# Group parts stored straight into their tile, counts placed ahead of the turning, empty rows and first weights issued earlier

## The edit

The first row of each group goes straight into `parts2`, and the row of `sums_dram` that holds the part of the group before is read into `parts2` in the same place, once the stores of the groups before have landed. `firsts_dram` and GpSimd's indirect read are gone. On TensorE the hits of chunk c - 1 are counted ahead of turning chunk c. On VectorE `norms(0)` follows `denominators(0)` at once, and the denominators of chunk c + 1 are made in the middle of `norms(c)`, where it waits for ScalarE's square root. ScalarE computes one square root ahead of the passage. The stores of empty rows wait for the first step of `route` only, and the first three tiles' W1 are loaded ahead of the waits for the scatters.

```diff
@@ sync engine @@
                 ge(sp, S["u_stored"], 48 * g)
-                sp.dma_start(firsts_dram[g:g + 1, :], sums[g % 2][0:1, :]).then_inc(S["u_stored"], 16)
+                sp.dma_start(parts2[g:g + 1, 0, :], sums[g % 2][0:1, :]).then_inc(S["u_stored"], 16)
+                sp.dma_start(parts2[g:g + 1, 1, :], sums_dram[bass.ds(first, 1), :]).then_inc(S["parts_read"], 16)
...
-            sp.wait_ge(S["u_stored"], 48 * NG)
-            sp.dma_start(parts2[:, 0, :], firsts_dram[:, :]).then_inc(S["parts_read"], 16)
...
-            sp.wait_ge(S["route"], ROUTE)
+            sp.wait_ge(S["route"], 1)
             for e in range(NX):
                 after = sp.value_load(fill_i[0:1, e:e + 1], min_val=0, max_val=NULL - P)
                 sp.dma_start(routed_dram[bass.ds(after, P), :], zrows[:, :]).then_inc(S["filled"], 16)
+
+            def load_weights(k, ex):
+                sp.dma_start(W1t[k][:, :, :], W1[bass.ds(ex, 1), :, :].rearrange("e (a p) h -> p (e a) h", p=P))\
+                    .then_inc(S[f"w1_ready{k}"], 16)
+
+            sp.wait_ge(S["route"], ROUTE)
+            for k in range(TR):
+                load_weights(k, sp.value_load(texp_i[0:1, k:k + 1], min_val=0, max_val=NX - 1))
             sp.wait_ge(S["filled"], 16 * (NX + 1))
             sp.wait_ge(S["sent0"], 16 * NC)
 
             def load_tile(t, k, i):
+                begun = isinstance(t, int) and t < TR
                 first = sp.value_load(row_i[0:1, bass.ds(t, 1)], min_val=0, max_val=NULL)
-                ex = sp.value_load(texp_i[0:1, bass.ds(t, 1)], min_val=0, max_val=NX - 1)
+                ex = None if begun else sp.value_load(texp_i[0:1, bass.ds(t, 1)], min_val=0, max_val=NX - 1)
                 ge(sp, S["tx_done"], t - TR + 1)
                 ge(sp, S["dest_ready"], t - TR + 1)
                 sp.dma_start(xt[k][:, :], routed_dram[bass.ds(first, P), :]).then_inc(S[f"xt_ready{k}"], 16)
-                ge(sp, S["h_done"], t - TR + 1)
-                sp.dma_start(W1t[k][:, :, :], W1[bass.ds(ex, 1), :, :].rearrange("e (a p) h -> p (e a) h", p=P))\
-                    .then_inc(S[f"w1_ready{k}"], 16)
+                if not begun:
+                    ge(sp, S["h_done"], t - TR + 1)
+                    load_weights(k, ex)
@@ GpSimd @@
             pool.wait_ge(S["u_stored"], 48 * NG)
-            nc.gpsimd.indirect_dma_start(parts2[:, 1, :], None, sums_dram,
-                                         bass.IndirectOffsetOnAxis(node0_row[:, 0:1], 0)).then_inc(S["lasts_read"], 16)
@@ VectorE @@
-            dve.wait_ge(S["parts_read"], 16)
-            dve.wait_ge(S["lasts_read"], 16)
+            dve.wait_ge(S["parts_read"], 16 * NG)
+            dve.wait_ge(S["u_stored"], 48 * NG)
...
@@ norms(c) @@
                 did(V.tensor_scalar(cstd[:, :], cmv[:, :, 1], 1.0 + LN_EPS, LN_EPS * LN_EPS, ALU.mult, ALU.add))
                 assert n[0] == HALF
-                dve.wait_ge(S["prep_act"], c + 1)
+                if c + 1 < NCH:
+                    denominators(c + 1)
+                dve.wait_ge(S["prep_act"], c + 2)
                 did(V.reciprocal(crstd[:, :], cstd[:, :]))
...
             denominators(0)
-            denominators(1)
+            norms(0)
             dve.wait_ge(S["rowc"], 4)
             V.tensor_copy(next_row[:, :], first_row[:, :]).then_inc(S["rows_begun"], 1)
             dve.wait_ge(S["rows_begun"], 1)
-            norms(0)
             for c in range(1, NCH):
-                if c + 1 < NCH:
-                    denominators(c + 1)
                 norms(c)
                 router(c - 1)
                 slots_of(c - 1)
@@ ScalarE, behind the exponential of the mend @@
+            A.activation(std[:, 0:1], ones[:, 0:1], ACT.Sqrt).then_inc(S["prep_act"], 1)
@@ TensorE @@
             for c in range(NCH):
-                turn_normed(c)
                 if c:
                     count_hits(c - 1)
+                turn_normed(c)
                 logits(c)
             count_hits(NCH - 1)
```

More of the change, by code:

```diff
@@ L120, in gnn_ffn @@
     sums_dram = nc.dram_tensor("node_sums", (NODES + P, AW), F32, kind="Internal").ap()
-    firsts_dram = nc.dram_tensor("first_sums", (NG, AW), F32, kind="Internal").ap()
     q_dram = nc.dram_tensor("q_table", (NODES + P, KW), F32, kind="Internal").ap()
@@ L341, in gnn_ffn @@
             e3_ready qk_chain qkp1 qkp2 qkp3 qk_done ke_ready prod_done c_ready ct_done fw_ready sm_ready smt_done
-            diff_ready w_exp w_beside w_ready seg_done m_saved u_copied u_stored parts_read lasts_read mended mend_turned
+            diff_ready w_exp w_beside w_ready seg_done m_saved u_copied u_stored parts_read mended mend_turned
             mend_exp mend_summed mend_done init_ready ex_w ex_small rowc token_no den prep prep_act
@@ L1016, in stepper, with denominators @@
                 return did, settle, n
+            def denominators(c):
+                dve.wait_ge(S[f"acc_in{c}"], 16)
+                one = den[:, c * CB * H:(c + 1) * CB * H]
+                V.tensor_scalar(one, acc[:, c * CB * AW:(c + 1) * CB * AW].rearrange("p (q d) -> p q d", d=DVA)[:, :, DV],
+                                DEN_EPS, None, ALU.add).then_inc(S["den"], 1)
+                dve.wait_ge(S["den"], 2 * c + 1)
+                V.reciprocal(one, one).then_inc(S["den"], 1)
             def norms(c):
```

## What the kernel has to compute

```python
xn = layernorm(x)
q, k, v = split(xn @ Wqkv + bqkv)
ke = k[t] + edge_attr @ Wk_rpe + bk_rpe
qe = q[s] * SCALE + edge_attr @ Wq_rpe + bq_rpe
compat = sum_d(qe * ke)                        # per edge and head
attn = segment_softmax(compat, s)              # over the edges of a source node
x = x + segment_sum(v[t] * attn, s)

xn = (x - mu) * rsqrt(var + EPS) * gamma + beta
logits = xn @ Wr + br
top_vals, top_idx = top_k(logits, 2)           # 2 of 8 experts
w = softmax(top_vals)
for e in range(8):
    y += (gelu(xn @ W1[e] + b1[e]) @ W2[e] + b2[e]) * w_full[..., e]
x = x + y
```

## Where the time went without the edit

| | us |
|---|---|
| median of 3 runs (1617.94 to 1622.43) | 1621.69 |
| the profiled execution | 1621.57 |
| its span in the trace | 1619.8 |
| group loop, 650 to about 1250 us: TensorE busy in 700 to 1200 | 466.81 of 500 |
| passage to the expert tiles, about 1260 to 1394 us: TensorE busy in 1260 to 1280 | 2.18 of 20 |
| expert tiles: TensorE busy in 1400 to 1500 | 99.49 of 100 |

### One profiled run, no edit

One profiled execution on the slowest core, in us unless ns is written; L12 is line 12 of the kernel. 1 busy time (PEld: TensorE's weight loads), 2 busy tenths in 40 slices (PEclk: granted clock), 3 DMA queues, 4 the chain that ended last, 5 costly groups with the idle time before them and its releaser, 6 DMA issues.

```text
span 1619.8 us, 37840 instructions
## 1 busy us (share of the span) xinstructions
PE 1294.6 (80%) x8496; PEld 1055.6 (65%) x8497; DVE 988.4 (61%) x3523; ACT 716.6 (44%) x2468; POOL 1027.1 (63%) x1032
## 2 busy tenths in 40 slices
PE   5867877787778773899999999999998154599997
PEld 5756655565566552677777777777776053599996
DVE  6586666666666563777767777777777365133332
ACT  4422222222222222665656666666665044355553
POOL 2067777777777776777777777777775047244443
PEclk9976566756565655999999999999999655799999
DMA  8901111111111116889988888888886423688884
GB/s 243 331 27 47 47 46 40 40 47 45 47 46 47 46 47 173 264 273 273 278 265 261 254 256 253 254 252 254 257 251 189 152 98 111 188 211 207 211 210 104
DMA packets 206353, 269.07 MB, mean 166 GB/s; under 512 B 71596, under 2 KB 160540, under 8 KB 206040
## 3 DMA queue, kind: packets, MB, share of 16 engines
q0 software_dynamic: 55024, 138.30, 30.4%
q1 hardware_dynamic: 151272, 130.21, 26.8%
HBM read 194.72 MB, written 74.72 MB: 166 GB/s over the span
## 4 chain that ended last, share of the span: by engine, by line
PE 34%; POOL 24%; issue 14%; DMA 12%; DVE 10%; ACT 3%; SPq 1%; DVEq 0%; POOLq 0%; ACTq 0%
POOL sorted_edges L610 12%; POOL kv L625 11%; DMA kv<-kv_table,rec 7%; PE bank L1686 6%; PE bank L1695 6%; PE bank L1591 5%; PE bank L1439 3%; DMA sorted_edges<-recb,pos 3%; PE bank L1569 3%; PE bank L1566 3%; DVE same L804 3%; PE bank L1563 2%; POOL routed_rows L655 1%; DVE loB L714 1%; ACT recb L1250 1%
## 5 line engine op out<-in xcount | busy, mean ns | idle before, releaser
L625 POOL DMA_INDIRECT kv<-kv_table,rec x492 | 470.9, 957 | 156.2 <-issue 132.2
L610 POOL DMA_INDIRECT sorted_edges<-recb,pos x392 | 402.9, 1028 | 204.5 <-issue 115.8
L1591 PE MATMUL bank<-wv,ohw 128*128 128x272 f32 x984 | 248.1, 395 | 1.0 <-ACT sums L1326 1.0
L1591 PEld LDWEIGHTS bank<-wv,ohw 128*128 128x128 f32 x984 | 179.0, 192 | 33.5 <-issue 1.5
L672 POOL DMA_INDIRECT out_x<-yt,dest x57 | 89.0, 1561 | 139.4 <-DVE yt L1189 80.3
L951 DVE TENSOR_TENSOR wv<-kv,bank 128x1024 f32<-128x1024 f32 x123 | 148.9, 1210 | 0.3 <-ACT bank L1317 0.3
L1503 PEld LDWEIGHTS bank<-cnt,loBT 128*128 128x128 f32 x784 | 129.3, 258 | 9.5 <-issue 9.3
L1563 PE MATMUL bank<-Wrpe,eaT 116*128 116x256 bf16 x492 | 96.9, 279 | 46.4 <-DMA kv<-kv_table,rec 41.0
L1503 PE MATMUL bank<-cnt,loBT 128*128 128x25 f32 x784 | 133.3, 326 | 0.7 <-DVE cnt L784 0.3
L1566 PE MATMUL bank<-qw,ohT 128*128 128x256 bf16 x738 | 124.1, 277 | 0.0
L1569 PE MATMUL bank<-kv,identb 128*128 128x256 bf16 x738 | 123.4, 277 | 0.0
(11 more groups left out here) (261 smaller groups left out, 2709.3 us busy)
## 6 DMA issues: line engine op xcount, KB each, us to landing
W1t<-in_L_ffn_W SPq DMA_DIRECT2D x57, 512.0 KB, 4.0
sorted_edges<-padrec SPq DMA_DIRECT2D x41, 360.0 KB
rec<-sorted_edges SPq DMA_DIRECT2D x123, 120.0 KB
node_sums<-sums SPq DMA_DIRECT2D x123, 119.0 KB
qw<-q_table SPq DMA_DIRECT2D x123, 96.0 KB
kv<-kv_table,rec POOLq DMA_INDIRECT x492
xt<-routed_rows SPq DMA_DIRECT2D x57, 130.0 KB, 3.1
sorted_edges<-recb,pos POOLq DMA_INDIRECT x392
```

Source lines behind the costliest of these rows:

```text
L610: nc.gpsimd.indirect_dma_start(rec_dram, bass.IndirectOffsetOnAxis(pos[k][:, j:j + 1], 0), recb[k][:, j, :], None).then_inc(S[f"scat{k}"], 16)
L625: nc.gpsimd.indirect_dma_start(kv[k][:, j, :], None, kv_dram, bass.IndirectOffsetOnAxis(rec[k][:, j, F_T:F_T + 1].bitcast(I32), 0)).then_i ...
L1591: mm = T.matmul(bank[2][:, 0:AW], oh32[k][:, :], wv[k % 2][:, j, :, :].rearrange("p h d -> p (h d)"), start=(j == 0), stop=(j == G - 1))
```

## A guess before measuring

The passage between group loop and expert tiles was taken as bound by one chain of short steps, not by an engine's total. Gains 6.0 + 1.8 + 0.6 + 5.7 + 3.0 = 17.1 us took 1621.7 to 1604.5 us, range 1599 to 1611.

## On the chip

Run time went up by 1.6%.

| | before | after |
|---|---|---|
| median, us | 1622.06 (4 runs, 1617.94 to 1622.52) | 1646.57 (4 runs, 1644.32 to 1650.59) |
| ratio to before | | 1.0165, 95% interval 1.0146 to 1.0184 |
| span of the profiled execution, us | 1619.8 | 1642.6 |
| large store of a group, first to last issue, us | 651.3 to 1260.5 | 650.5 to 1298.6 |
| the same, divided by 122 intervals | 4.993 | 5.312 |

The change made the kernel slower by 24.5 us. The profile says that two things of opposite sign happened: the group loop lost 38.2 us, and what lies behind it won 15.4 us; together 22.8 us, the difference of the spans.

A forecast was written before the change was run, and what follows sets the result against it.

The forecast's parts named there:

- The step that failed: Group loop: one more issue, about 0.5 us, costs nothing, as its queue waits up to 1.2 us and GpSimd sets the period.
- The strongest way to slower: Group loop: the extra small transfer delays record loads 0.2 us in each of 123 groups, costing 25 us; slower: 2%.
- last landing to VectorE's first use of the parts: Parts of shared nodes: the 6.54 us wait for the indirect read goes, one issue of about 0.5 us stays; 6.0 us off.
- from there to VectorE's first division of the first chunk: First chunk: moving the second denominators and the row copy, plus gaps, takes 1.8 us off.
- from that division to the first scatter: First chunk: the table load goes, the denominators fill part of its place; 0.6 us off.
- first to last of 50 scatters: Later chunks: scatters queue end to end, the thirty-first starting at 1353.2 instead of 1359.12; 5.7 us off.
- last scatter to the first tiles' matmuls: First tiles: the second tile's rows no longer queue behind 512 KB of weights; 6.54 us becomes about 3.5, 3 us off.
- tiles: Expert tiles after the passage: TensorE is busy 99.49 of 100 us, so time won ahead should reach the end.
- The mend: Parts of shared nodes behind the group loop: its 6.54 us wait for the indirect read was to go; 6.0 us off.
- the table load: First chunk: a load of 1.28 us goes, but the denominators fill 0.65 us of its place; 0.6 us off.
- the moved denominators: First chunk: moving the second denominators takes 0.87 us off, 0.65 of it the reciprocal; part of a 1.8 us gain.
- the counts ahead of the turning: Later chunks: counts no longer wait for the 2.39 us turning; 15.66 us a chunk become about 13.1.

## Review

### Why the prediction was wrong

**The cause.** The change put one more issue and one dearer issue into the list that the sync engine works through for each of 123 groups: 4.26 us without waits became 5.04, where GpSimd's gathers need 5.0. The same two issues stand in the trip from the landing of one group's stores to the landing of the next group's, which became 5.2 us long. The group's period, the time from one large store's issue to the next, rose from 4.993 to 5.312 us, and the loop lost 38 us. With the handling of the parts put back alone the kernel took 1612.1 us (0.9950 of before, 0.9931 to 0.9970) and the period was 5.000; with two needless register loads a group and no transfer added to that, it took 1674.8 us, at a period of 5.461: a list that is too long is enough by itself. Of the 38 us the list alone makes up 20 to 27 by an estimate (from the periods of 5.038 and 5.461 us that the same kernel had with one and with two needless loads, at lists of 4.82 and 5.34 us), and the longer trip the rest.

**The step that failed.** The prediction put the added issue in the group loop at nothing: the sync engine waits "up to 1.2 us, before the store of the first row", GpSimd sets the period, "so it costs nothing there". With the two transfers in it the group loop lost 38.2 us. The row it cited, the waits of the sync engine for ScalarE's copy, read 33.2 us, 56 times, longest 1.2. It took the longest wait for the slack. The slack is the sum of all waits of that engine over the groups: 74.1 us in 108 groups, at most 0.69 us, with half of it in another row (34.1 us for the stores' landing). Against it stood 0.78 us, not 0.5: the issue from tile to tile was taken to cost what the issue to memory had cost, and took 0.55 us instead of 0.27.

**The second miss, in the same place.** The small transfers stand between the landing of one group's stores and the issue of the next group's large store. The prediction did not look at that trip. With the sync engine's list shortened by a fixed address for the query rows and the trip left long, the kernel took 1622.2 us, the period was 5.116 us, and the sync engine waited for the landing in 97 of some 105 groups: 15 us of the loop for the trip alone.

**The strongest way to slower** was named with 1629 us, as a delay of the record loads by 0.2 us a group in transfer engines that are 88% busy. The mean busy share fell in the loop (0.88 to 0.85 between 800 and 1200 us), and register loads without any transfer made a loss of the same kind: 53 us over the kernel before. With both small transfers kept and the list short the loop lost 15 us, and 64% of its chain of waits were landings of the stores; that the transfers' own load has a part in these 15 us is not excluded. That loads come late was right as the way in which the loss shows (GpSimd waited 51.9 us for query rows where it had waited 0.8), the main origin was not; and 2% was far too little for a step whose margin had not been worked out.

**Issue time against transfer time.** The Trainium skill, in "DMA: Bandwidth & Descriptors", section "Issuing engines are not separate DMA queues", says of issuing from several engines that it saves only the time to initiate a transfer, "which is usually small relative to the DMA itself". For one transfer the trace agrees: 0.36 us of issue, about 3.3 us to landing. Summed over a turn of the loop it is no longer small: seven issues and two register loads are a list of 5.04 us, as long as the 5.0 us of GpSimd's gathers.

**The terms behind the loop**, which were to give 17.1 us together and gave 15.4, counted from the last landing on:

| term | forecast, us | measured, us (after against before) |
|---|---|---|
| last landing to VectorE's first use of the parts | 6.0 | 6.8 (6.96 to 0.12); the forecast had taken off 0.5 for the issue ahead of that landing |
| from there to VectorE's first division of the first chunk | 1.8 | 2.8 (17.52 to 14.77) |
| from that division to the first scatter | 0.6 | 1.0 (26.55 to 25.59) |
| first to last of 50 scatters | 5.7 (its two start times differ by 5.9) | 3.8 (69.92 to 66.08); 5.7 with the parts put back (64.20) |
| last scatter to the first tiles' matmuls | 3.0 | 1.2 (11.12 to 9.94) |
| tiles | 0 | -0.2 (lost) |

The mend, the table load, the moved denominators and the counts ahead of the turning did what was said of them. Of the 2.8 us of the second row 1.8 are the moved denominators; the other 0.9 us were not foreseen and lie between the end of the mend's sum and the first denominators (11.25 us before, 10.31 after, 11.30 with the parts put back), where the issue of the scatter of the mended rows took 1.56 us before and 0.98 after. Why is not shown. The scatters ran end to end, at 1.27 us each, from the second chunk on; in the kernel after several took 1.2 to 2.1 us. The last term was mis-sized, 1.2 us instead of 3.0: loading the first weights early did take 2.6 us from the first tiles (6.54 to 3.92 us), but the landing of the last scatter, which the tiles wait for, went from 2.51 to 4.57 us (4.70 with the parts put back). The 1.5 MB of weights are issued from 1401.85 us on and are in the transfer engines at the same time. That this is the reason was read from the times and not tested.

### What to carry to other kernels

An engine that only issues transfers is an engine with a list like the others: add up its steps without waits for one turn of the loop, and compare with the period; the slack is the sum of all its waits divided by the turns, never the longest one. A few microseconds saved once behind a loop are dear when they are paid by an issue in each of 123 turns: here 6.8 us were bought with 38. Where a transfer may only be issued when the last one has landed, what is issued between the landing and the large transfer lengthens that trip in every turn, and is paid where the trip sets the pace. A row of waits has to be held against the program's order before it counts as waiting: a copy that ends while an issue is under way may belong to the next turn.

### What the runs showed of the hardware

The issue of the same 1.1 KB row took 0.27 us to memory, 0.55 us from tile to tile (medians of 123), and a read of such a row from memory 0.32 us at a register's address. A value loaded into a register costs the sync engine 0.54 us when another follows or precedes it, and dropping the load together with the address made from it took the step from 1.39 to 0.47 us (medians). With the list just under the period (4.82 against 5.0 us) the loop was slower by 0.04 us a group only, and with a list of 5.34 us the period was the list and 0.12 us more.
